# The first two graphs of a two-layer graph kernel, with a prologue written out engine by engine

## What was changed

Each engine gets a prologue of its own, written out step by step, in place of the slots -4 to -1 (TensorE: to 1); GpSimd keeps its slots. H of graphs 0 and 1 is transposed by TensorE against a bf16 identity, into PSUM, where ScalarE widens it; from graph 2 on the DMA does it as before. The rows b1, gamma and beta are loaded once (one partition) on ScalarE's DMA queue and spread over the partitions by products with a row of ones; W1 and W2 are on ScalarE's queue too. S and U of both graphs 0 and 1 stand before G is made. bW_b is awaited on VectorE ahead of slot 0, and Wlo is made in slot 1. b2 is held once and read with a stride of zero. The slot functions keep their order otherwise. Helpers such as `form_s`, `form_u`, `high_s` or `bias_z` hold the code that stood in the slots.

```diff
-        return (g - j2) * 8 + 16
+        return (g - j2) * 8
...
+        ident_bf = sb("ident_bf", [P, P], BF16)
...
-        b2_b = sb("b2_b", [P, CT, D])
+        b2_b = sb("b2_b", [P, D])
+        rows = sb("rows", [1, 3, DH])
+        ones_row = sb("ones_row", [1, P])
...
-        gamma_b, beta_b = (x1[:, q].rearrange("p t d -> p (t d)") for q in range(2))
+        b2_2 = b2_b[:].unsqueeze(1).to_broadcast([P, CT, D])
...
+        GAMMA_BANK, BETA_BANK, B1_BANK, FIRST_HT_BANK = 6, 6, 1, (0, 3)
+        gamma_b, beta_b = ps[:, GAMMA_BANK], ps[:, BETA_BANK]
+        psHT = [ps[:, bank, 0:C].bitcast(BF16) for bank in FIRST_HT_BANK]
...
-            def load_w1_w2():
-                sp.dma_start(W1n, W1.rearrange("(t p) d -> p t d", p=P)).then_inc(s_w1, 16)
-                sp.dma_start(W2n, W2.rearrange("(t p) d -> p t d", p=P)).then_inc(s_w2, 16)
-                sp.dma_start(gamma_b, row(gamma, DH)).then_inc(s_w2, 16)
-                sp.dma_start(beta_b, row(beta, DH)).then_inc(s_w2, 16)
+            def row(vec, n):
+
+                return bass.AP(tensor=vec.tensor, offset=vec.offset, ap=[[0, P], [1, n]])
 
             def load_rest():
-                sp.dma_start(b1_b[:], row(b1, DH)).then_inc(s_wb, 16)
-                sp.dma_start(b2_b[:], row(b2, D, CT)).then_inc(s_wb, 16)
+                sp.dma_start(Wn[:], W.rearrange("(t p) d -> p t d", p=P)).then_inc(s_wb, 16)
+                sp.dma_start(b2_b[:], row(b2, D)).then_inc(s_wb, 16)
...
                 sp.dma_start(bL_b[:], row(b, D)).then_inc(s_wb, 16)
-                sp.dma_start(Wn[:], W.rearrange("(t p) d -> p t d", p=P)).then_inc(s_wb, 16)
...
-            run_slots(sp, slot, LAST - 2)
+            for g in range(2):
+                load_adj(g, g)
+            load_x(0, 0)
+            load_wd(0, 0)
+            load_x(1, 1)
+            load_wd(1, 1)
+            load_adj(2, 2)
+            load_wd(2, 2)
+            sp.wait_ge(v_h, 3)
+            turn_h(2, 0)
+            load_x(2, 2)
+            load_rest()
+            load_adj(3, 3)
+            load_wd(3, 3)
+            load_x(3, 3)
+            run_slots(sp, slot, 0, LAST - 2)
...
+            nc.gpsimd.memset(ones_row[:], 1.0).then_inc(s_id, 1)
...
-            pool.wait_ge(s_id, 10)
+            pool.wait_ge(s_id, 11)
+            nc.gpsimd.tensor_copy(ident_bf[:], ident[:]).then_inc(s_id, 1)
...
+            def load_weights():
+
+                for q, vec in enumerate((b1, gamma, beta)):
+                    nc.scalar.dma_start(rows[:, q], vec.rearrange("(o h) -> o h", o=1)).then_inc(s_rows, 16)
+                nc.scalar.dma_start(W1n, W1.rearrange("(t p) d -> p t d", p=P)).then_inc(s_w1, 16)
+                nc.scalar.dma_start(W2n, W2.rearrange("(t p) d -> p t d", p=P)).then_inc(s_w2, 16)
+
+            def widen_first_h(g):
+
+                act.wait_ge(p_ht, g + 1)
+                for e in range(CT):
+                    last = nc.scalar.activation(HT[:, g, e], psHT[g][:, e * C:(e + 1) * C], ACT.Copy,
+                                                accum_out=cnt[:, g, e:e + 1])
+                last.then_inc(a_ht, 1)
+
+            def copy_b1():
+                act.wait_ge(r_ps, 1)
+                nc.scalar.copy(b1_b[:], ps[:, B1_BANK]).then_inc(b1_in, 1)
...
-            run_slots(act, slot, LG - 1)
+            load_weights()
+            widen_first_h(0)
+            high_x(0, 0, 0)
+            copy_b1()
+            widen_first_h(1)
+            scale_hb(0, 0, 0)
+            high_x(1, 1, 1)
+            high_s(0, 0)
+            w1_high()
+            scale_hb(1, 1, 1)
+            high_u(0, 0)
+            high_s(1, 1)
+            relu(0, 0, 1)
+            relu(0, 0, 0)
+            widen_h(2, 2, 0)
+            high_x(2, 2, 0)
+            g_high()
+            high_v(0, 0, 0)
+            high_v(0, 0, 1)
+            high_u(1, 1)
+            scale_hb(2, 2, 0)
+            copy_bw()
+            w_high()
+            run_slots(act, slot, 0, LG - 1)
...
-            def gamma_beta_products():
-
-                dve.wait_ge(s_w2, 3 * 16)
-                for m, vec, total in ((Gn, gamma_b, g_sum), (Bn, beta_b, b_sum)):
-                    for o in range(DT):
-                        last = nc.vector.scalar_tensor_tensor(m[:, o], W2n[:, o], 1.0, vec, ALU.mult, ALU.mult,
-                                                              accum_out=total[:, o:o + 1])
-                    last.then_inc(gb_n, 1)
-
-            def wait_biases():
-                dve.wait_ge(s_wb, 4 * 16)
+            def products(m, vec, total, spread):
+
+                dve.wait_ge(s_w2, 16)
+                dve.wait_ge(r_ps, spread)
+                for o in range(DT):
+                    last = nc.vector.scalar_tensor_tensor(m[:, o], W2n[:, o], 1.0, vec, ALU.mult, ALU.mult,
+                                                          accum_out=total[:, o:o + 1])
+                last.then_inc(gb_n, 1)
...
+            def clear_h(g, j, j2):
+                dve.wait_ge(s_adj[j], loaded(g, j))
+                if live(g, -4):
+                    dve.wait_ge(s_ht[j2], turned(g - 2, j2))
+                elif live(g, -2):
+                    dve.wait_ge(p_ht, g - 1)
+                nc.vector.tensor_scalar(Hb[:, j2].rearrange("p e t c -> p t e c"),
+                                        adj_t[:, j].rearrange("p t (e c) -> p t e c", c=P), 0.0, None,
+                                        ALU.not_equal).then_inc(v_h, 1)
...
-            run_slots(dve, slot, LG - 1)
+                    stats_v1(t + 1, (k + 1) % 2)
+
+            clear_h(0, 0, 0)
+            clear_h(1, 1, 1)
+            low_s(0, 0)
+            w1_low()
+            scalars(0, 0)
+            low_u(0, 0)
+            low_s(1, 1)
+            clear_h(2, 2, 0)
+            products(Gn, gamma_b, g_sum, 2)
+            dve.wait_ge(b1_in, 1)
+            bias_z(0, 0, 0, 1)
+            centre_g()
+            bias_z(0, 0, 0, 0)
+            stats_v1(0, 0)
+            products(Bn, beta_b, b_sum, 3)
+            spread_b()
+            g_low()
+            one_diagonal(0, 0)
+            one_diagonal(1, 1)
+            dve.wait_ge(bw_in, 1)
+            run_slots(dve, slot, 0, LG - 1)
...
+            def turn_first_h(g):
+
+                pe.wait_ge(v_h, g + 1)
+                for e in range(CT):
+                    for c in range(CT):
+                        last = nc.tensor.transpose(psHT[g][:, e * C + c * P:e * C + (c + 1) * P], Hb[:, g, e, c],
+                                                   ident_bf[:])
+                last.then_inc(p_ht, 1)
+
+            def spread_row(q, bank):
+                nc.tensor.matmul(ps[:, bank], ones_row[:], rows[:, q], start=True, stop=True).then_inc(r_ps, 1)
...
+            pe.wait_ge(s_id, 12)
+            turn_first_h(0)
+            pe.wait_ge(s_rows, 3 * 16)
+            spread_row(0, B1_BANK)
+            spread_row(1, GAMMA_BANK)
+            turn_first_h(1)
+            form_s(0, 0, 0)
+            transpose_w1()
+            pe.wait_ge(b1_in, 1)
+            form_u(0, 0, 0)
+            form_s(1, 1, 1)
+            pe.wait_ge(w1_lo, 1)
+            form_r(0, 0, 1)
+            form_r(0, 0, 0)
+            form_u(1, 1, 1)
+            pe.wait_ge(gb_n, 1)
+            spread_row(2, BETA_BANK)
+            transpose_g()
+            turn_v(0, 0)
+            spread_beta()
+            pe.wait_ge(gg_lo, 1)
+            form_w(0, 0)
+            form_s(2, 2, 0)
+            run_slots(pe, slot, 2, LG + 1)
```

More of the change, by code:

```diff
@@ L53, in live, with run_slots @@
         return not isinstance(t, int) or 0 <= t + off < NG
-    def once(t, at, step):
-        if isinstance(t, int) and t == at:
-            step()
     def once_at(t, at):
         return isinstance(t, int) and t == at
-    def run_slots(eng, slot, last):
-        for t in range(FIRST, LOOP_FROM):
+    def run_slots(eng, slot, first, last):
+        for t in range(first, LOOP_FROM):
             slot(t, t % UNROLL)
@@ L399, in slot @@
                     nc.gpsimd.tensor_tensor(Behi[:, j2], Be[:, j2], ones_sq[:, 0:CT], ALU.mult).then_inc(g_behi, 1)
-            run_slots(pool, slot, LG - 1)
+            run_slots(pool, slot, FIRST, LG - 1)
             v_scale(LG, LJ2)
@@ L425, in g_w_high, with copy_bw, w_high, high_s @@
                     "p t c -> p (t c)")).then_inc(gg_hi, 1)
+            def copy_bw():
                 act.wait_ge(b_ps, 1)
                 nc.scalar.copy(bW_b[:], ps[:, B_BANK, 0:D]).then_inc(bw_in, 1)
+            def w_high():
+                act.wait_ge(s_wb, 3 * 16)
+                nc.scalar.copy(Whi[:], Wn[:]).then_inc(ww_hi, 1)
+            def high_s(g, j):
+                act.wait_ge(p_s, g + 1)
+                nc.scalar.copy(Shi[:, j], ps[:, S_BANK[0]:S_BANK[0] + 2, 0:C]).then_inc(a_s, 1)
+            def relu(g, j2, half):
+                act.wait_ge((v_z0, v_z1)[half], g + 1)
+                nc.scalar.activation(v[:, j2, half], z[:, j2, half], ACT.Relu).then_inc((a_relu0, a_relu1)[half], 1)
```

(205 more changed lines are left out.)

72 lines of the change are left out of this document (13 added, 59 removed).

## What the kernel has to compute

```python
# x, adj: (32, 256, 256) float32; W1 (512, 256), W2 (256, 512), W (256, 256)
def hypergraph_conv(x, adj, W, b):
    H = (adj != 0).astype(x.dtype)
    w = adj.reshape(N, -1)[:, :C]
    xw = jnp.einsum('ncd,hd->nch', x, W)
    Dn = jnp.einsum('nce,ne->nc', H, w);  Dn = jnp.where(Dn > 0, 1.0 / Dn, 0.0)
    Be = H.sum(axis=1);                   Be = jnp.where(Be > 0, 1.0 / Be, 0.0)
    m = Be[:, :, None] * jnp.einsum('nce,nch->neh', H, xw)
    return Dn[:, :, None] * jnp.einsum('nce,neh->nch', H, m) + b
def _L0_gnn_ref(x, adj, W1, b1, gamma, beta, W2, b2):
    h = layer_norm(relu(hypergraph_conv(x, adj, W1, b1)), gamma, beta)
    return hypergraph_conv(h, adj, W2, b2) + x
def _L1_gnn_ref(inputs, adj, W, b):
    norm = _gcn_norm(adj)   # dinv * max(H, eye) * dinv
    return tanh(einsum('bnm,bmo->bno', norm, einsum('bnf,fo->bno', inputs, W)) + b)
x = _layernorm(x + _L0_gnn_ref(...))
x = _layernorm(x + _L1_gnn_ref(...))
```

## Where the time went without the edit

| | |
|---|---|
| time, median of 3 | 450.61 us (450.2 to 452.4) |
| profiled execution: its own time, its span | 451.75 us, 450.0 us |
| busy, share of the span: TensorE, VectorE, ScalarE, GpSimd | 93%, 91%, 73%, 83% |
| chain that ended last: TensorE's share | 84% |
| granted clock, mean | 0.98 |

### Profiler output for the unedited kernel

One profiled execution on the slowest core, in us unless ns is written; L12 is line 12 of the kernel. 1 busy time (PEld: TensorE's weight loads), 2 busy tenths in 40 slices (PEclk: granted clock), 3 DMA queues, 4 the chain that ended last, 5 costly groups with the idle time before them and its releaser, 6 DMA issues.

```text
span 450.0 us, 9655 instructions
## 1 busy us (share of the span) xinstructions
PE 417.5 (93%) x3092; PEld 398.0 (88%) x3092; DVE 409.3 (91%) x1086; ACT 326.9 (73%) x706; POOL 374.6 (83%) x707
## 2 busy tenths in 40 slices
PE   0589999999999999999999999999999999999871
PEld 0568999999999999999999999999999999999771
DVE  0678899999999999999999999999999999999965
ACT  2465776788778877788778877788787877786442
POOL 2636888999999989999999999999999999986722
PEclk9989999999999999999999999999999999999958
DMA  7912222321223323321233333331223432100001
GB/s 202 229 37 61 60 60 58 84 60 34 75 61 81 82 82 82 82 80 31 70 64 82 82 82 82 82 75 35 75 61 82 107 84 58 38 25 24 25 23 70
DMA packets 62904, 32.23 MB, mean 72 GB/s; under 512 B 36512, under 2 KB 62240, under 8 KB 62880
## 3 DMA queue, kind: packets, MB, share of 16 engines
q1 hardware_dynamic: 62880, 31.93, 28.4%
HBM read 19.33 MB, written 8.39 MB: 62 GB/s over the span
## 4 chain that ended last, share of the span: by engine, by line
PE 84%; DVE 3%; issue 1%; ACT 1%; POOL 0%; POOLq 0%; DVEq 0%
PE ps L837 78%; PE ps L901 6%; PE ps L918 0%; POOL res L342 0%; DVE vlo L602 0%; DVE hwlo L772 0%; POOLq L88 0%; DVE zlo L583 0%; ACT x L455 0%; DVE hw L767 0%; DVE xdlo L644 0%; ACT hwhi L523 0%; DVE a_pre L637 0%; DVE y L590 0%; DVE z L735 0%
## 5 line engine op out<-in xcount | busy, mean ns | idle before, releaser
L383 POOL TENSOR_TENSOR hwlo<-hw,hwhi 128x512 fp32r<-128x512 f32 x31 | 47.4, 1530 | 9.9 <-ACT hwhi L465 9.9
L455 ACT ACTIVATE x<-y,nb_y,rs_y 128x256 f32<-128x256 f32 x62 | 33.9, 594 | 13.2 <-POOL nb_y L332 13.0
L387 POOL TENSOR_TENSOR xlo<-x_t,xhi 128x512 fp32r<-128x512 f32 x32 | 42.0, 1312 | 0.0
L342 POOL TENSOR_TENSOR res<-x,th 128x512 f32<-128x512 f32 x31 | 40.2, 1296 | 1.6 <-ACT th L437 1.6
L837 PE MATMUL ps<-HBhi,HT 128*128 128x258 f32 x128 | 26.5, 289 | 15.8 <-POOL HBlo L362 12.5
L602 DVE TENSOR_TENSOR vlo<-ps,vhi 128x512 fp32r<-128x512 f32 x64 | 40.7, 677 | 0.0
L837 PE MATMUL ps<-W1lo,uhi 128*128 128x512 f32 x128 | 40.3, 396 | 0.0
L837 PE MATMUL ps<-Ghi,vhi 128*128 128x256 f32 x248 | 39.3, 280 | 1.0 <-DVE vlo L602 1.0
L837 PE MATMUL ps<-W1hi,ulo 128*128 128x512 f32 x128 | 40.2, 395 | 0.0
L837 PE MATMUL ps<-W1hi,uhi 128*128 128x512 f32 x128 | 40.2, 395 | 0.0
L837 PE MATMUL ps<-Glo,vhi 128*128 128x256 f32 x248 | 39.6, 282 | 0.0
(11 more groups left out here) (158 smaller groups left out, 1557.1 us busy)
## 6 DMA issues: line engine op xcount, KB each, us to landing
adj_t<-in_adj_dram SPq DMA_DIRECT2D x32, 256.0 KB, 2.7
x_t<-in_x_dram SPq DMA_DIRECT2D x32, 256.0 KB, 3.0
out_dram<-out_t SPq DMA_DIRECT2D x30, 256.0 KB, 2.3
wd_t<-in_adj_dram SPq DMA_DIRECT2D x64, 1.0 KB, 2.3
z<-in_L_gnn_W_dram SPq DMA_DIRECT2D x2, 512.0 KB, 5.4
HTb<-Hb SPq DMA_TRANSPOSE x32, 3.1
b_b<-in_L_gnn_b_dram SPq DMA_DIRECT2D x2, 256.0 KB, 5.6
out_dram<-out_t SPq DMA_DIRECT2D x4, 128.0 KB, 1.8
```

The costliest lines, as they stand in the source:

```text
L342: nc.gpsimd.tensor_tensor(res[:, j2], x1[:, j], th[:, j2], ALU.add).then_inc(g_res, 1)
L383: nc.gpsimd.tensor_tensor(hwlo[:, j2], hw[:, j2], hwhi[:, j2].bitcast(F32), ALU.subtract).then_inc(g_w, 1)
L387: nc.gpsimd.tensor_tensor(xlo[:, j2], x_t[:, j], xhi[:, j2].bitcast(F32), ALU.subtract).then_inc(g_x, 1)
L455: last = nc.scalar.activation(x1[:, j, c], y[:, j2, c], ACT.Identity, bias=nb_y[:, j2, c:c + 1], scale=rs_y[:, j2, c:c + 1])
```

## A guess before measuring

TensorE work was taken to bound the kernel from 43.84 us, behind a prologue of waits. Moving the first form_w from 32.6 to 29.4 takes 3.2 us off 450.6, giving 447.4 us, range 445.0 to 450.6.

## Measured

New time over old: 1.0116, so slower.

The changed kernel takes 456.26 us against 450.2 us (median of 7 runs each): ratio 1.0116, 95% interval 1.0084 to 1.0147. By the ratio it is slower by 5.2 us (the two medians lie 6.1 us apart), where 3.2 us less were forecast. The profiled execution has a span of 454.5 us against 450.0.

The account below looks back on a forecast made before the run.

Parts of the forecast that it names:

- its marker: Start of TensorE's first form_w (graph 0), with the same work behind it: from 32.57 to about 29.4 us.
- The transpose by TensorE brings H of graph 0 to ScalarE near 4.6 instead of 8.56 us: Prologue, ScalarE's start on H: four small TensorE transposes replace the DMA, moving it from 8.56 to near 4.6 us.
- A one-row product takes 0.8 to 1.7 us: Prologue, TensorE: three added one-row products of 512 columns cost 0.8 to 1.7 us each, two before graph 1's transposes.
- The first S starts at 10.4: Prologue, TensorE: first S at 10.4 instead of 12.49 us, a gain of 2.1.
- turn_v comes 12.0 us behind S, at 22.4: Prologue, TensorE: both U, both S and R wait for no DMA of H; turn_v near 22.4, gaining 7 us.
- form_w comes 7.0 us behind turn_v, because ScalarE's queue ends in bW_b and VectorE waits for it: Before form_w: VectorE awaits bW_b until near 27.5, then subtracts for v (1.28 us); form_w starts at about 29.4.
- What the marker gains comes off the end whole: After the prologue: TensorE work bounds the kernel from 43.84 us, so the 3.2 us saved ahead shortens the total fully.
- The rival, a late DMA transpose of graph 2: ScalarE's queue: graph 2's H some 4.6 us late puts form_w at 34.0, kernel at 452.0 us; slower overall given 0.06.

## Afterwards

### Why the prediction was wrong

The changed kernel is 1.2% slower (ratio 1.0116; 456.26 against 450.2 us). The main cause is the order of issue in the new prologue, at two places. First, W1 and W2, 512 KB each, go out on ScalarE's queue at 1.9 us beside the two small loads of graph 0's first row and diagonal (1 KB each), which then take 8.3 us (last issue 2.77, used 11.04) and hold the first S. With the weights issued 2.9 us later, and nothing else changed, they are used at 5.95, the first form_w starts 3.4 us sooner and the ratio falls from 1.0116 to 1.0008. Second, VectorE splits v only after it has waited for bW_b, which stands in ScalarE's queue behind Ghi, both halves of v, u and HBhi. That lengthens TensorE's idle time ahead of form_w to 3.57 us, and in the trace TensorE's clock halves in it. With that wait and the two unit diagonals moved behind the split, the ratio falls to 1.0020. With these two edits and the small loads issued first, the ratio is 0.9947 (0.9928 to 0.9967), so that the loss came from the order and not from the prologue as such. Of the 2.1 us by which that kernel is below the old one, though, only 0.3 to 1.3 are left between executions with the same mean clock.

The forecast put the first form_w, its marker, at 29.4 us (S: the first product with H; turn_v: the transpose of v; form_w: the product of v with G, which needs v split), and it started at 34.44. The 5.0 us are three errors, one of them to the other side: the first S came 3.75 us later than forecast, the work from S to turn_v took 2.9 us longer, and the time from turn_v to form_w was 1.6 us shorter. A fourth error came behind that marker. Step by step:

- *The transpose by TensorE brings H of graph 0 to ScalarE near 4.6 instead of 8.56 us.* Right: 4.79.
- *A one-row product takes 0.8 to 1.7 us.* The two early ones took 3.70 us together, 1.85 each and above the range, the later one 1.05. This was in the forecast start of S and did little: with the weights later S starts at 10.70, against 10.4.
- *The first S starts at 10.4.* This step failed by 3.75 us (14.15). The forecast followed H alone and took all other inputs as ready; it did not ask when the row and diagonal land, though the diff moves their issue behind adj of graph 1 and x, and puts 1 MB of weights beside them. With the weights later S starts at 10.70, so the rest of this term was sound. The Trainium skill ("DMA: Bandwidth & Descriptors", "Issuing engines are not separate DMA queues") says that transfers started by different engines run on the same 16 DMA engines and interleave. The runs agree: a later issue on ScalarE's queue made SyncE's loads land 5.1 us sooner (used at 5.95 for 11.04), and a place further up in SyncE's queue only handed the wait to x (used at 10.48 instead of 8.26).
- *turn_v comes 12.0 us behind S, at 22.4.* It came 14.9 us behind S, at 29.04, and about as late behind S with the weights later (14.9) and with the three edits (14.7), so late inputs are not the reason. TensorE waits for only 1.1 us in that stretch, but until about 19.5 us its products run at half rate (S of graph 0 takes 2.06 us, S of graph 1 at 20.57 takes 1.18). At the later rate those 5.4 us would be about 2.7, an estimate that covers nearly all of the 2.9. What the forecast took for this stretch it doesn't say.
- *form_w comes 7.0 us behind turn_v, because ScalarE's queue ends in bW_b and VectorE waits for it.* The wait is there, but it is shorter: bW_b was ready 3.7 us behind turn_v instead of 5.1, since ScalarE had widened graph 2 and split its x before turn_v began, and form_w came 5.4 us behind turn_v. Before it was 3.15, and with v split sooner 4.0. The terms that the forecast names add up to 28.8 and not to its 29.4; the 0.6 us between are not accounted for.
- *What the marker gains comes off the end whole.* This failed too, by 2.9 us, and it is what turns 1.9 us at the marker into 4.8. TensorE idles for 3.57 us ahead of form_w, the granted clock goes to 0.50 (1.2 GHz) at 33.2, and form_w takes 5.3 us instead of 2.9. With twenty products that nobody reads put in that wait the clock stays at 1.00, form_w takes 2.95 us and the kernel gains 0.5% (ratio 1.0064). The profile before had the sign of it: its PEclk line shows an 8 in the third slice, where the clock halves 1.3 us after TensorE has resumed from an idle time of 3.31 us; the forecast didn't ask whether the first form_w would keep its clock. The Trainium skill ("TensorE: Matmul & The Clock Gate", "Part 1: The HAM clock gate") says that the chip sets this clock to half or full by how busy TensorE has been; the run with the products agrees. In the two kernels whose clock stayed at full the second form_w starts 11.7 us after the first, in the changed one 14.2, so the clock costs 2.5 us. The other 0.4 are there in both of them too, against 11.3 in the kernel before, and are TensorE's longer wait for v (0.84 us instead of 0.42). VectorE now makes Wlo in that stretch (0.59 us in the chain at 45.14), but no run took Wlo away, so that this is the reason is not shown.
- *The rival, a late DMA transpose of graph 2.* It didn't happen: ScalarE widened graph 2 at 27.54, straight behind its relu.

The kernel with the three edits starts form_w at 29.49, where the forecast had 29.4. That is luck: its turn_v came at 25.48 instead of 22.4, 3.1 us late, and form_w only 4.0 us behind it instead of 7.0, with VectorE's wait for bW_b gone, which the forecast had counted in. With the weights later and that wait kept, form_w started at 31.03, 1.5 us before that of the old kernel and half of the 3.2 us forecast.

What stays open: when the clock falls. In the trace of the kernel with the three edits it fell at 31.0, behind only 2.17 us of idle time and 1.5 us after TensorE had resumed, and it stayed at full behind the same 2.17 us with v split sooner alone. So the length of that wait alone does not decide it. There is one trace for each kernel, and the one with the three edits is of an execution with an unusually low mean clock (0.979, where the eleven others had 0.985 to 0.991), so the fall at 31.0 may be no trait of that kernel.

### What to carry to other kernels

When a diff moves loads to another engine's queue, list for the first consumer every input, with its issue and its landing, small ones above all: here a load of 1 KB took 8.3 us beside 1 MB of weights. Issue bulk weights only after the inputs of the first chain have landed, or nearly. And price a TensorE wait of some microseconds ahead of dense work twice: once for the wait, and once for the work behind it at half the clock. A shorter wait can gain both, as the sooner split of v did (1.7 us at the first form_w, 4.2 us one graph later), but that is not sure: with the three edits the same wait was followed by a fall. Where the granted clock varies between executions, compare those with the same mean clock before a difference of 2 us is put down to an edit. And when a forecast marker is met, check the steps that lead to it: two errors of 3 us made one right number here.

### What the runs showed of the hardware

Products that nobody reads, put into a wait of 3.57 us, made the kernel 0.5% faster (ratio 1.0064 for 1.0116). A load of 1 KB took 3.2 us from its last issue to its use (2.77 to 5.95) without the 1 MB of weights beside it and 8.3 us with them, while the two stood on different engines' queues. Issued ahead of the weights at 1.75 us, it still took 4.3 us beside them (used at 6.06) against 2.3 without (4.05, in the kernel with the three edits). The first products of a kernel ran at half rate even where the granted clock reads 1.00: the first S of the changed kernel took 2.06 us at 14.15, where S of graph 1 took about 1.2 us at 20.57.
